# A spectral tower with token layers: wider weight tiles in the mode mix, the input loaded earlier, token pieces in other slots

## The chip, the cores and the metric

One core of a Trainium2 chip runs the kernel. The time is device time in microseconds for one execution of the whole program. Everything is in float32.

## The reference, cut to what matters

The input is 64 images of 64 x 64 pixels with 3 channels. A tower of four spectral layers turns each into 64 rows of 64 numbers. Those rows then go through a small attention and a memory layer that gathers keys and values from a table.

```python
h = layer_norm(x @ fc0_w + fc0_b, ln0_g, ln0_b)
for i in range(LAYERS):                          # 4 layers, width 32
    x_ft = jnp.fft.rfft2(h)
    out_ft[:, :, :M1, :M2]  = einsum('bixy,ioxy->boxy', x_ft[:, :, :M1, :M2], w1)    # "the mix", 12 x 12 modes
    out_ft[:, :, -M1:, :M2] = einsum('bixy,ioxy->boxy', x_ft[:, :, -M1:, :M2], w2)
    h = layer_norm(irfft2(out_ft) + conv1x1(h), ...)   # gelu but in the last layer
h = fc3(gelu(fc2(gelu(fc1(h)))))                 # one number per pixel
h = layernorm(h + attention(h))                  # relu attention, causal
# memory layer: per token and head, 16 of 64 x 64 key pairs by two top-16 and one more top-16
k = einsum('bnhk,bnhkd->bnhd', kv_scores, keys_table[ind])
v = einsum('bnhk,bnhkd->bnhd', kv_scores, values_table[ind])
h = layernorm(h + softmax_attention(q, k, v) @ Wo)
```

## The kernel before

The 64 images are taken in 8 **groups** of 8 images. A group holds two **quads** of four images, whose 32 channels each fill the 128 partitions. A group passes five **stages**: four spectral layers and a last stage with the three dense layers (fc1, fc2, fc3). The buffer `h` holds the pixels between stages, channels on partitions.

A spectral layer has two parts. Its **steps** are 16 steps of 512 pixels, laid over each other in 25 slots (`STEP_SLOTS`): TensorE makes y (L273 in the first layer, L281 and L282 in the others), ScalarE squares and copies it (L491, L494), VectorE sums the squares (L618), computes the inverse root once every four steps (L636 to L642) and scales (L649), TensorE transposes (L294), ScalarE writes `h` (L501), TensorE transposes again (L301), VectorE copies (L657), TensorE makes the row transform (L310). The last nine slots, the drain, have no new step. Then come the **mode steps**: f3 (L405), mix (L422), ts (L434), hi (L444) and t3 (L456). Each makes 6 or 8 PSUM banks of results. Even banks are read by ScalarE, odd ones by VectorE. Each engine has two banks in turn, and TensorE waits for the bank two back in the same engine's pair.

The **mix** multiplies 288 modes, each by its own complex 32 x 32 weights. Before, one chunk is 12 modes and one bank; for each mode TensorE makes real and imaginary part as an accumulated pair, on four blocks of 32 partitions: 96 calls a chunk, 576 a layer. A float32 call shows in the trace as two MATMUL and two LDWEIGHTS. The weights come in six pieces into three buffers (`wm`); piece k + 3 is loaded once chunk k is done. `xs` and `m2`, the mix's input and output, lie in `xg`, which also receives the input pixels of a group.

The **token work** (class `Ffn`) of a group's 512 rows is cut into 4 tiles of 128 rows. Per tile there is a row load (`hin`), a selection (`PRE`: `hT` to `pick2sum`, nearly all on VectorE: L1203 maxima, L1205 their places, L1207 replacement, L1259 sums of candidates, L1281 to L1286 picking), a softmax of weights (`expw` on ScalarE, L1163; `norm` on VectorE, L1293), 128 gathers on GpSimd (L1048; eight batches of 16 into two buffers), scaling of the gathered rows on ScalarE (`scale`, L1158), their sum on VectorE (`fold`, `sum`: L1302, L1308, L1312), and the attention (`POST`: `h1Tq` to `store`). A batch's buffer is gathered anew once its sum is done. Small matmuls of the token work (`JOBS`) share one PSUM bank, so each waits until the job before it was read.

All engines follow one order, written out ahead: after each slot of the tower stands a list of token events, the same on each engine (`slots`). `EVENTS` gives each event a due time in units of a tile; `slot_times` gives each slot a length, and an event goes to the slot in which its time falls. A mix of six chunks has three such slots. The work of one group's tiles runs beside the next group's tower: tile 0's selection begins at the end of the group that makes its rows. After the last group the rest runs alone.

The input of a group is loaded on SyncE's queue at the start of the group, after all row stores of the group before.

## Time and profile before

| | us |
|---|---|
| median of three runs | 7188.04 |
| lowest, highest | 7183.36, 7193.13 |
| the profiled run | 7203.6 |
| its span in the profile | 7201.7 |

| engine | busy us | share of the span |
|---|---|---|
| TensorE matmuls | 4954.2 | 69% |
| TensorE weight loads | 3883.9 | 54% |
| VectorE | 4194.6 | 58% |
| ScalarE | 3650.3 | 51% |
| GpSimd | 4079.4 | 57% |

The shares are means over stages with different limits. The first tenth of the span has no gathers, the last tenth has little but gathers. In the chain that ended last, TensorE has 37% of the span, VectorE 21%, "issue" (an engine that waits for nothing the profile shows) 18% and GpSimd 12%.

### The profile page before, as it was taken

What the parts mean: (1) busy time and instruction counts of PE and PEld (TensorE: products, weight loads), DVE (VectorE), ACT (ScalarE), POOL (GpSimd) and SP (SyncE); (2) the same over time, 40 slices, a digit from 0 to 9 for tenths busy, and PEclk for the clock granted to TensorE, in tenths of its full rate; (3) what the DMA queues carried; (4) which work ended last, traced back from release to release, by engine and by line L of the source; (5) the groups of instructions that cost most, each with busy time, mean ns of one, the idle gap of its engine ahead of it and who ended that gap; (6) DMA issues with size and microseconds to landing.
All of it is one profiled execution on the core that took longest, in us unless ns stands there. A gap on an engine that the chain in (4) does not pass through costs nothing.

```text
span 7201.7 us, 169674 instructions
## 1 busy us (share of the span) xinstructions
PE 4954.2 (69%) x62188; PEld 3883.9 (54%) x62188; DVE 4194.6 (58%) x14117; ACT 3650.3 (51%) x8988; POOL 4079.4 (57%) x4100
## 2 busy tenths in 40 slices
PE   8787777777776777767777777767778677771111
PEld 7764666366664666456663666636665566631111
DVE  4346666666665665566665656666665656654431
ACT  4345544645565555645446445565556454572322
POOL 0002666656665665746666466656666466666775
PEclk9897877868886787867778687877888677785555
DMA  1001222111221111112121111211121122211111
GB/s 38 22 15 27 60 64 58 45 51 56 59 58 46 55 56 55 54 41 58 56 62 45 49 56 55 60 47 56 56 58 54 42 58 58 62 43 45 51 52 41
DMA packets 181053, 364.88 MB, mean 51 GB/s; under 512 B 87424, under 2 KB 89472, under 8 KB 179840
## 3 DMA queue, kind: packets, MB, share of 16 engines
q0 software_dynamic: 131072, 268.70, 13.5%
q1 hardware_dynamic: 49104, 84.75, 3.9%
q8 instruction: 518, 8.49, 0.5%
q14 instruction: 359, 2.94, 0.1%
HBM read 351.06 MB, written 2.10 MB: 49 GB/s over the span
## 4 chain that ended last, share of the span: by engine, by line
PE 37%; DVE 21%; issue 18%; POOL 12%; ACT 8%; DMA 2%; SPq 1%; DVEq 1%; ACTq 0%; POOLq 0%
POOL ffn L1048 12%; PE psum L422 8%; PE psum L310 4%; PE psum L294 2%; PE psum L405 2%; PE psum L342 2%; DVE ffn L1205 2%; PE psum L281 2%; DVE ffn L1308 2%; DVE pl L657 2%; PE psum L282 2%; PE psum L273 2%; ACT ffn L1158 2%; PE psum L434 2%; DVE yz L649 2%
## 5 line engine op out<-in xcount | busy, mean ns | idle before, releaser
L1048 POOL DMA_INDIRECT ffn<-in_kv,ffn x4096 | 4079.2, 996 | 3077.2 <-issue 1878.9
L1158 ACT ACTIVATE ffn<-ffn 128x128 f32<-128x128 f32 x4096 | 1296.0, 392 | 620.7 <-DMA ffn<-in_kv,ffn 620.0
L422 PE MATMUL psum<-xg,wm 32*32 32x16 f32 x36864 | 568.3, 207 | 458.8 <-issue 424.2
L422 PEld LDWEIGHTS psum<-xg,wm 32*32 32x32 f32 x36864 | 530.1, 145 | 502.1 <-issue 495.1
L618 DVE TENSOR_REDUCE ssq<-sq 128x16 f32<-128x512 f32 x640 | 437.2, 684 | 495.3 <-ACT yz L494 446.4
L281 PEld LDWEIGHTS psum<-wconv,h 128*128 128x128 f32 x4096 | 556.9, 208 | 286.4 <-ACT yz L494 200.4
L491 ACT ACTIVATE sq<-psum 128x512 f32<-128x512 f32 x640 | 379.6, 593 | 629.9 <-PE psum L282 229.0
L281 PE MATMUL psum<-wconv,h 128*128 128x128 f32 x4096 | 614.0, 297 | 121.2 <-ACT yz L494 120.8
L294 PE MATMUL psum<-cst,yz 128*128 128x128 f32 x2560 | 455.2, 306 | 290.2 <-DVE yz L649 231.1
L294 PEld LDWEIGHTS psum<-cst,yz 128*128 128x128 f32 x2560 | 320.7, 155 | 596.7 <-DVE yz L649 336.0
L310 PE MATMUL psum<-cst,pl 128*128 128x96 f32 x4096 | 617.7, 303 | 19.2 <-DVE pl L657 18.5
L310 PEld LDWEIGHTS psum<-cst,pl 128*128 128x128 f32 x4096 | 588.1, 222 | 23.6 <-issue 16.0
L282 PE MATMUL psum<-xg,cst 96*128 96x512 f32 x1024 | 559.6, 629 | 0.0
L710 DVE COPY xg<-psum 128x192 f32<-128x192 f32 x96 | 46.1, 481 | 792.2 <-PE psum L422 768.5
L1302 DVE TENSOR_TENSOR ffn<-ffn 128x1024 f32<-128x1024 f32 x256 | 312.1, 1219 | 313.5 <-ACT ffn L1158 310.9
L501 ACT ACTIVATE h<-psum,lnc 128x512 f32<-128x512 f32 x512 | 397.5, 776 | 107.7 <-PE psum L294 105.4
L649 DVE TENSOR_TENSOR yz<-yz,rs 128x512 f32<-128x512 f32 x640 | 438.0, 684 | 3.3
L1140 ACT ACTIVATE ffn<-psum 128x512 f32<-128x512 f32 (+1 forms) x352 | 167.2, 475 | 493.9 <-PE psum L1086 110.1
L657 DVE COPY pl<-psum 128x512 f32<-128x512 f32 x512 | 349.5, 685 | 111.3 <-PE psum L310 107.4
L568 ACT ACTIVATE xg<-psum 128x192 f32<-128x192 f32 x96 | 47.3, 493 | 684.1 <-PE psum L422 669.4
L494 ACT ACTIVATE yz<-psum 128x512 f32<-128x512 f32 x640 | 379.1, 592 | 0.0
L301 PE MATMUL psum<-cst,h 128*128 128x128 f32 x2048 | 354.0, 301 | 18.2 <-DVE pl L657 13.8
(146 smaller groups left out, 8618.1 us busy)
## 6 DMA issues: line engine op xcount, KB each, us to landing
wm<-in_modes SPq DMA_DIRECT2D x192, 384.0 KB
ffn<-in_kv,ffn POOLq DMA_INDIRECT x4096
tower<-pl SPq DMA_DIRECT2D x512, 2.0 KB
xg<-in_x SPq DMA_DIRECT2D x16, 192.0 KB
ffn<-in_consts SPq DMA_DIRECT2D x1, 1497.0 KB, 11.6
ffn<-tower SPq DMA_DIRECT2D x32, 32.0 KB
out<-ffn SPq DMA_DIRECT2D x32, 32.0 KB
cst<-in_consts SPq DMA_DIRECT2D x1, 786.0 KB, 4.4
```

The costliest lines, as they stand in the source:

```text
L281: mm(y[:, j * P:(j + 1) * P], blk, w, start=(j == 0), stop=False, skip_group_check=True)
L282: last = mm(y, fwi[0:96, (r % 2) * P:(r % 2 + 1) * P], gi[0:96, at:at + BANK], start=False, stop=True, skip_group_check=True)
L294: last = nc.tensor.transpose(t_bank[:, j * P:(j + 1) * P], z[:, j * P:(j + 1) * P], ident)
L310: last = mm(a_bank[at % 2][:, j * 96:(j + 1) * 96], p[:, j * P:(j + 1) * P], fw, start=True, stop=True)
L422: last = mm(out[rows, m * 16:(m + 1) * 16], wm[rows, w0 + ri * 32:w0 + (ri + 1) * 32], xs[rows, x0 + 16 * ri:x0 + 16 * ri + 16], start=(ri ...
L491: A(sq[:, (i % 2) * BANK:(i % 2 + 1) * BANK], y, ACT.Square, scale=WIDTH ** -0.5)
L501: A(pixel_run(h, i // 8, i), t_bank.rearrange("p (j x) -> p j x", x=P), fn, scale=lnc[:, 0:1], bias=lnc[:, 1:2]).then_inc(s_h, 1)
L618: V.tensor_reduce(ssq[:, b * 64 + (i % 4) * 16:b * 64 + (i % 4 + 1) * 16], sq[:, (i % 2) * BANK:(i % 2 + 1) * BANK].rearrange("p (a c) -> ...
L649: V.tensor_tensor(z, z, r, ALU.mult).then_inc(s_z, 1)
L657: V.tensor_copy(pl[:, (i % 2) * BANK:(i % 2 + 1) * BANK], b_bank[i % 2]).then_inc(s_bD, 1)
L1048: self.nc.gpsimd.indirect_dma_start(out=self.gb[:, at:at + 128], out_offset=None, in_=self.d["kv"], in_offset=bass.IndirectOffsetOnAxis(ap ...
L1158: last = A(row, row, ACT.Identity, scale=self.wt[:, n * TOPK + k:n * TOPK + k + 1])
```

## The change

It has three parts.

1. **The mix.** For one mode TensorE now loads a weight tile of 64 columns (real and imaginary part beside each other) and multiplies it with all 32 input columns, in one call with no accumulation: 4 calls a mode, 288 a layer. That makes four products of a weight part and an input part, of which two are needed; they stand in neighbouring blocks of 32 partitions. A chunk of 12 modes now fills two banks, one for each evacuating engine, so the mix has 12 banks (`N_MIX`). Each bank is copied in four parts of 32 partitions, each picking the needed half of its columns (`mix_dst`, `mix_src`). The sum of the two products is made in ts, by a constant (`cbd2`) that adds two blocks; ts has 24 calls of 64 columns in place of 12 calls of 128. `m2` moves to `dk`. The mix has six token slots in place of three.
2. **The input.** It is loaded straight into rows 0 to 12 of `h`, quad 0 at slot 16 of the last stage of the group before, quad 1 at slot 24, each as four pieces and the row of ones. The first group's load waits for the products of the set-up, which lies in the same buffer. The memset at the start goes to `h`.
3. **The token pieces.** Gather-bound pieces (`scale`, `fold`, `sum`) are placed by a table of slot times (`TIME`), all others by a table of the room that VectorE has in a slot (`ROOM`), in which a mix slot counts 3.5, a step slot 1.0 and one with the inverse root 0.2. Orders within a tile are kept by `timetable`. The exponential and the normalisation of the weights are due earlier and apart, the attention's exponential at 1.83 tiles in place of 2.1.

```diff
-N_F3, N_MIX, N_TS, N_HI, N_T3 = 6, 6, 6, 6, 8
+N_F3, N_MIX, N_TS, N_HI, N_T3 = 6, 12, 6, 6, 8
+CHUNKS = N_MIX // 2
...
-MODE_SLOTS = {"f3": (2, 5), "mix": (1, 3, 5), "ts": (5,), "hi": (2, 5), "t3": (3, 7)}
+MODE_SLOTS = {"f3": (2, 5), "mix": (1, 3, 5, 7, 9, 11), "ts": (5,), "hi": (2, 5), "t3": (3, 7)}
...
-            sp.dma_start(xg[32 * q:32 * q + 12, 0:PX], d["x"][bass.ds(g * 24 + q * 12, 12), :]).then_inc(s_x[q], 16)
-            sp.dma_start(xg[32 * q + 12:32 * q + 13, 0:PX], d["ones"]).then_inc(s_x[q], 16)
+            for u in range(4):
+                at = slice(u * (PX // 4), (u + 1) * (PX // 4))
+                sp.dma_start(h[0:12, q * PX + u * (PX // 4):q * PX + (u + 1) * (PX // 4)],
+                             d["x"][bass.ds(g * 24 + q * 12, 12), at]).then_inc(s_x[q], 16)
+            sp.dma_start(h[12:13, q * PX:(q + 1) * PX], d["ones"]).then_inc(s_x[q], 16)
...
+                if n % 8 == 1 and n > 8 and ahead:
+                    q = n // 8 - 1
+                    sp.wait_ge(s_fc1, g * (PAIRS * 8) + 32 * (q + 1))
+                    sp.nop(nofuse=True)
+                    load_x(g + 1, q)
...
-                    for ri in range(2):
-                        for k in range(4):
-                            rows = slice(32 * k, 32 * k + 32)
-                            last = mm(out[rows, m * 16:(m + 1) * 16], wm[rows, w0 + ri * 32:w0 + (ri + 1) * 32],
-                                      xs[rows, x0 + 16 * ri:x0 + 16 * ri + 16], start=(ri == 0), stop=(ri == 1))
-                last.then_inc(full, 1)
-                if n in MODE_SLOTS["mix"]:
+                    last = []
+                    for k in (0, 2, 1, 3):
+                        rows = slice(32 * k, 32 * k + 32)
+                        out = (out0, out1)[k // 2][64 * (k % 2):64 * (k % 2) + 64, m * 32:(m + 1) * 32]
+                        last.append(mm(out, wm[rows, w0:w0 + 64], xs[rows, x0:x0 + 32], start=True, stop=True))
+                last[2].then_inc(full0, 1)
+                last[3].then_inc(full1, 1)
+                if 2 * c + 1 in MODE_SLOTS["mix"]:
...
-                for m in range(2):
-                    at = (n // 2) * 384 + (2 * (n % 2) + m) * 96
-                    last = mm(out[0:96, m * P:(m + 1) * P], m2[:, at:at + 96], cbd, start=True, stop=True)
+                for m in range(4):
+                    at = n * 384 + m * 96
+                    last = mm(out[0:96, m * 64:(m + 1) * 64], m2[:, at:at + 96], cbd2, start=True, stop=True)
...
-                V.tensor_copy(mix_dst(m2, n), mix_src(src)).then_inc(s_bD, 1)
+                for part in range(4):
+                    last = V.tensor_copy(mix_dst(m2, n, part), mix_src(src, part))
+                last.then_inc(s_bD, 1)
...
-    events += [(0.1, "expw"), (0.11, "norm")]
+    events += [(0.02, "expw"), (0.06, "norm")] if first else [(-0.17, "expw"), (-0.12, "norm")]
...
+TIME = slot_ends(3.5, 2.5, 3.5, {"f3": 3.0, "mix": 4.0, "ts": 5.0, "hi": 4.0, "t3": 4.0}, (3.0, 5.6, 3.5))
+ROOM = slot_ends(1.0, 2.0, 0.2, {"f3": 0.7, "mix": 3.5, "ts": 0.5, "hi": 0.7, "t3": 0.7}, (1.0, 1.5, 2.0))
```

TensorE's order in the mix of layer 0, in the loop over groups, before. L1108 is a token job (scores of the attention), L422 the mix; REGISTER_ALU rows compute the values that waits compare with.

```order
L1108 MATMUL psum<-ffn30,ffn31 128x128 x4
L410 REGISTER_ALU
L411 REGISTER_ALU
L398 REGISTER_ALU
L422 MATMUL psum<-xg,wm 32x16 x96
L398 REGISTER_ALU
L422 MATMUL psum<-xg,wm 32x16 x192
L413 REGISTER_ALU
L422 MATMUL psum<-xg,wm 32x16 x96
```

And in the changed kernel, where L425 is the mix, L1130 and L1144 are token jobs:

```order
L415 ISA
L400 REGISTER_ALU x2
L425 MATMUL psum<-xg,wm 64x32 x48
L1096 REGISTER_ALU
L1130 MATMUL psum<-ffn0,ffn17 128x256 x2
L425 MATMUL psum<-xg,wm 64x32 x48
L1096 REGISTER_ALU
L1144 MATMUL psum<-ffn30,ffn31 128x128 x4
L400 REGISTER_ALU x2
L425 MATMUL psum<-xg,wm 64x32 x48
```

One or two token jobs now stand between chunks of 48 calls; before, chunks were 96 calls and the same jobs stood ahead of the mix.

VectorE's order at the same place before. L710 is the evacuation of a mix bank, L1205, L1207 and L1203 are pieces of a tile's selection:

```order
L1205 MAX_INDEX ffn20<-ffn19,ffn18 128x8 x8
L1176 REGISTER_ALU
L702 REGISTER_ALU
L710 COPY xg<-psum 128x24x8
L1207 MATCH_REPLACE ffn18<-ffn19,ffn18 128x64 x8
L1176 REGISTER_ALU
L1203 MAX ffn19<-ffn18 128x8 x8
L1176 REGISTER_ALU
L702 REGISTER_ALU
L710 COPY xg<-psum 128x24x8
L1205 MAX_INDEX ffn20<-ffn19,ffn18 128x8 x8
```

And in the changed kernel, where L716 is the evacuation and L1239, L1241, L1243, L1353 and L1356 are token pieces:

```order
L707 REGISTER_ALU
L716 COPY dk<-psum 32x24x8 x4
L1267 REGISTER_ALU
L1239 MAX ffn19<-ffn18 128x8 x8
L1212 REGISTER_ALU
L707 REGISTER_ALU
L716 COPY dk<-psum 32x24x8 x4
L1350 REGISTER_ALU
L1353 TENSOR_TENSOR ffn32<-psum,ffn0 128x512
L1356 TENSOR_REDUCE ffn35<-ffn32 128x4
L1241 MAX_INDEX ffn20<-ffn19,ffn18 128x8 x8
L1212 REGISTER_ALU
```

Each evacuation is four small copies, there are six of them a mix in place of three, and between them stand whole pieces of selection and of the attention's scores that stood in the steps and the other mode steps before.

## Rows read from the trace of the kernel before

**Rows 1.** Busy time by stretch, group 0: mode phase, its mix, steps, drain.

```profile
core 0: us, PE busy (x) PEld busy (x) DVE busy (x) ACT busy (x) POOL busy (x), PEclk, DMA share, GB/s
...
82.90:135.30 52.40, 35.02 (x1280) 32.85 (x1281) 9.68 (x15) 9.89 (x18) 0.00 (x0) 0.71 0.09 26
89.50:120.30 30.80, 15.97 (x1152) 15.04 (x1152) 1.44 (x3) 1.74 (x5) 0.00 (x0) 0.56 0.14 43
138.40:184.00 45.60, 43.41 (x301) 34.84 (x300) 33.43 (x85) 28.53 (x52) 0.00 (x0) 1.00 0.08 27
184.00:199.40 15.40, 14.10 (x124) 13.34 (x122) 7.25 (x12) 8.84 (x18) 0.00 (x0) 1.00 0.00 1
```

**Rows 2.** Busy time by stretch, group 4: steps, modes, mix, four layers; last stage.

```profile
3116.40:3240.40 124.00, 98.57 (x495) 88.29 (x496) 84.13 (x254) 65.59 (x165) 55.86 (x58) 0.61 0.14 41
3240.40:3297.30 56.90, 38.49 (x1289) 35.39 (x1288) 28.57 (x152) 20.52 (x58) 29.77 (x31) 0.70 0.21 60
3248.70:3281.20 32.50, 18.25 (x1152) 16.89 (x1152) 8.33 (x63) 4.98 (x17) 14.36 (x16) 0.53 0.26 74
3297.30:3408.20 110.90, 84.16 (x509) 68.70 (x507) 78.13 (x193) 67.52 (x170) 79.79 (x78) 0.83 0.20 57
3408.20:3480.00 71.80, 47.53 (x1310) 43.73 (x1310) 28.92 (x140) 21.84 (x58) 32.06 (x34) 0.64 0.18 51
3420.20:3456.20 36.00, 19.65 (x1160) 18.25 (x1160) 10.19 (x58) 4.98 (x17) 14.26 (x16) 0.51 0.22 65
3480.00:3578.70 98.70, 76.11 (x464) 61.13 (x463) 78.80 (x238) 63.17 (x160) 73.92 (x72) 0.88 0.21 60
3578.70:3654.60 75.90, 56.89 (x1342) 51.00 (x1342) 25.23 (x91) 25.12 (x68) 32.74 (x34) 0.62 0.17 48
3595.90:3630.40 34.50, 21.70 (x1169) 19.93 (x1168) 6.54 (x22) 4.81 (x15) 9.72 (x11) 0.50 0.21 59
3654.60:3746.40 91.80, 73.58 (x455) 59.74 (x453) 83.18 (x312) 58.43 (x141) 67.95 (x67) 0.89 0.21 61
3746.40:3809.90 63.50, 45.02 (x1326) 41.98 (x1326) 21.85 (x34) 26.61 (x77) 36.77 (x38) 0.68 0.21 60
3753.20:3792.30 39.10, 22.87 (x1173) 21.16 (x1173) 8.12 (x13) 10.90 (x38) 23.70 (x24) 0.53 0.27 76
3809.90:3966.90 157.00, 110.19 (x597) 46.13 (x596) 94.10 (x355) 106.30 (x231) 102.99 (x104) 0.90 0.19 50
```

**Rows 3.** Timeline of TensorE, first mix: start, length, line, count, idle before.

```profile
89.50 2.25 PE L422 MATMUL psum<-xg,wm 32*32 32x16 f32 x243 [0.98 <-DVE xg L708]
93.81 1.90 PE L422 MATMUL psum<-xg,wm 32*32 32x16 f32 x128 [2.05 <-issue]
```

**Rows 4.** Busy time by stretch, where group 4 begins.

```profile
3109.00:3115.00 6.00, 0.00 (x0) 0.00 (x0) 3.07 (x32) 0.00 (x0) 1.46 (x2) 0.50 0.60 101
3115.00:3121.00 6.00, 4.58 (x19) 4.13 (x20) 1.35 (x8) 2.47 (x8) 0.00 (x0) 0.50 0.06 9
...
3163.00:3169.00 6.00, 6.00 (x27) 5.27 (x25) 2.98 (x6) 3.30 (x8) 4.47 (x6) 0.50 0.22 57
```

**Rows 5.** Who waited for whom, 3116 to 3240: us, times, longest.

```profile
PE psum L273 <- DMA xg<-in_ones: 24.0, 1, 24.0
```

**Rows 6.** Timeline of VectorE, one mix evacuation and what follows it.

```profile
2763.63 0.48 DVE L710 COPY xg<-psum 128x192 f32<-128x192 f32 x1 [9.23 <-PE psum L422]
2763.97 1.20 DVE L1302 TENSOR_TENSOR ffn<-ffn 128x1024 f32<-128x1024 f32 x1
```

**Rows 7.** Timeline of VectorE, eight maxima of one piece.

```profile
2791.35 1.09 DVE L1203 MAX8 ffn<-ffn 128x8 f32<-128x64 f32 x8
```

**Rows 8.** Groups by line and form, index search.

```profile
L1205 DVE FIND_INDEX8 ffn<-ffn 128x8 uint32<-128x64 f32 x1024 | 201.8, 218 | 0.0
```

**Rows 9.** Who waited for whom, whole span.

```profile
DVE ffn L1293 <- ACT ffn L1163: 113.5, 23, 12.7
```

**Rows 10.** Busy time by stretch, the gathers after the last group.

```profile
6503.00:7158.30 655.30, 95.85 (x338) 72.83 (x338) 234.54 (x961) 193.53 (x622) 498.14 (x512) 0.50 0.19 52
```

137 lines of the change are left out of this document (75 added, 62 removed).

## The prediction

> **What bounds the kernel now.** I read the busy shares first, then busy time by stretch, then the waits. No engine fills the span: TensorE has 69%, VectorE 58%, so the limit changes with the stage and I cut the trace into stages. Group 0 carries almost no token work and shows the tower alone. One of its mode phases lasts 52.4 us, and its mix takes 30.8 of them, with TensorE busy for 16.0, VectorE for 1.4 and ScalarE for 1.7 [rows 1]. The timeline of that mix says why: 243 matmuls run in 2.25 us, then TensorE idles 2.05 us although nothing holds it ("issue"), runs 128 in 1.90, idles again, and so on [rows 3]. So a matmul takes 9.3 ns in the first burst and 14.8 in the second, but from 91.75 to 120.3 the other 909 take 28.5 us, 31.4 ns each. The mix is paced by the supply of instructions, not by the array. The granted clock meanwhile falls to the lower level (0.56 on average) because TensorE sits idle [rows 1].
>
> Group 4 is the steady case [rows 2]. Its 850.5 us are: steps of four layers 124.0 + 110.9 + 98.7 + 91.8 = 425.4; mode phases 56.9 + 71.8 + 75.9 + 63.5 = 268.1, of which mix 32.5 + 36.0 + 34.5 + 39.1 = 142.1; last stage 157.0. The steps take 61.0 in the clean part of group 0 (45.6 for the first sixteen, 15.4 for the nine drain slots) [rows 1], so token work costs about 180 us there. VectorE explains it: it is busy for 83.2 of 91.8 us in the fourth layer, and for 78 to 84 in the others, against 28.6, 28.9, 25.2 and 21.9 in the mode phases [rows 2]. VectorE is full in the steps and nearly idle in the mix, which waits for TensorE's instructions. GpSimd's gathers are no bound yet: after the last group, where little holds them, 512 of them take 655 us [rows 10], and a group lasts 850.
>
> **The mix in group 0.** 1152 matmuls become 576 (288 calls), and as many weight loads. If supply stays the limit, the first 243 take twice 9.3 ns each for twice the columns, 4.5 us, and the other 333 take 31.4 ns, 10.5 us: 15 us in place of 30.8. Bounds: 12.5 if supply runs on under the longer bursts, 30.8 if each new matmul costs twice an old one in all. I take 15, since the idle in rows 3 is the part that halves. Four layers: -63 us. The step behind it (ts) now has 24 matmul records more, each with half the columns. A matmul of the steps costs 144 ns (43.41 us by 301) [rows 1], so the bounds are 0 and 3.5 us a layer; I take 1.5, +6. The first input load now waits for the set-up products, since it lands in their buffer: between 0 and the 24 us of rows 5, I take +4. Group 0: -53.
>
> TensorE's page in the Trainium skill, "TensorE: Matmul & The Clock Gate", section "LDWEIGHTS (loading the stationary operand)", says that a weight load takes its columns divided by 1.2, in ns, whatever its rows. By that rule, as an estimate, 1152 loads of 32 columns take 30.7 us and 576 loads of 64 columns take 30.7 us too: the mix would not move. The bursts of rows 3 speak against it as the limit here.
>
> **The mix in groups 1 to 7.** Here what hides under TensorE today is the next limit. The evacuation of each pair of banks was one copy and is now four on 32 partitions each, with the same 192 elements per partition; ScalarE and VectorE each make 24 in place of 3. On VectorE such a copy lasts 0.48 us and lets the next instruction start after 0.34 [rows 6]. Per layer that is 24 x 0.34 = 8.2 us in place of 1.0 (at the full 0.48: 11.5; if fewer partitions made it cheaper, down to some 6). ScalarE bears about the same and is busy for only 5 to 11 us of each mix [rows 2], so it follows. Then the token pieces: the order of the change puts far more of them between these copies. In layer 0 they are 4 rounds of maxima at 1.09 [rows 7], 3 index searches at 8 x 0.218 = 1.74 [rows 8], 2 replacements like them, a pair of candidate sums (21 small adds, about 4.6), a masked score (1.4) and one complete fold and sum (1.20 [rows 6] + 1.4): 21 us. Priced the same way the other layers get 20, 14 and 11: 66 us in all, against 27.4 today (busy time of VectorE in the four mixes, less 1.44 each [rows 1, 2]). With 4 x 8.2 for copies this is 99 us, so VectorE, not TensorE, sets the mix; for replies between the engines and the edges I add 11: 110 us, 4.6 for each of 24 slots, in place of 142. That is -32 a group. Bounds: 90 (no replies, cheap copies) and 142 (no gain).
>
> **The other mode steps.** f3, ts, hi and t3 take 268.1 - 142.1 = 126.0 us a group; in group 0 they take 21.6 a layer, 86 in all [rows 1, 2]. Most pieces leave them (VectorE does about 38 us of them there now, by the same subtraction of busy times, and will do about 13), so of 40 us excess 26 go and 6 come back with the ts matmuls: 106, -20 a group.
>
> **The steps.** The pieces that leave the mode steps go to the mix; the sum of pieces in the step slots stays at about 112 us a group. Inside a layer they move from the first sixteen slots (83 to 61) to the nine drain slots (29 to 52), where VectorE is busy for 7.3 of 15.4 us in group 0, against 33.4 of 45.6 [rows 1]. Since VectorE is the bound in both, this frees little. What does shrink is waiting: the normalisation of weights stood right behind its exponential and waited for ScalarE 113.5 us in 23 long cases, 4.9 each [rows 9]; it now stands one or more slots later. Four times 4.9 would be 20 a group; but exponentials and transposes of the attention now enter layers 2 and 3, whose steps were free of them. I take -12, from bounds -60 (of the 101 us in which VectorE idles in the steps, 425.4 - 324.2 [rows 2], more than half goes) and +10.
>
> **The input load.** TensorE waits 24.0 us for it at the start of a group [rows 5], and now it will not, since the load goes to h during the last stage. But VectorE works on the next tile's selection nearly throughout that wait. It is free for 2.9 and 4.65 us only, in the two stretches around the arrival [rows 4]. So the wait is worth 7.5 us, at seven boundaries: -53. Its cover is VectorE; were that gone, it would be 24. The five DMAs per half that SyncE issues stand between row stores and wait for products made slots before.
>
> **Sum.** The profiled run took 7203.6 us. Group 0 -53; boundaries -53; mix 7 x -32 = -224; other mode steps 7 x -20 = -140; steps 7 x -12 = -84. Together -554: 7203.6 - 554 = 6650. The gathers behind the last group (655 us, nothing hides them) stay. The profiled run lies 15.6 above the median of the runs shown, so the forecast is 6635.
>
> **Rivals.** (B) The waits inside the steps go as well, because each slot now holds fewer jobs that answer each other. Then the steps give 60 in place of 12: 7 x 48 = 336 more, 6299. Speaks for it: 101 us of idle VectorE; against: TensorE sits at the lower clock there and is itself full (6.00 of 6 us, clock 0.50) [rows 4]. The gathers' floor (655 and a start) would not yet stop it: a group of 850 - 79 - 48 = 723. (C) The array takes as long for 576 wide tiles as for 1152 narrow ones. Group 0 loses 63, the others 7 x 32: 6922. Against it stand the idle stretches of rows 3. This is where the skill's rule above would lead. (D) Supply improves, but the copies cost their full 0.48 us and replies take the rest, so that the mix stays at 142 in groups 1 to 7: 6635 + 224 = 6859. (E) Slower than before: every mix slot now holds jobs passed from TensorE to ScalarE to VectorE, and VectorE, in order, waits for each reply as it did in rows 9, 4.9 us. A slot then costs 4.6 + 4.9 = 9.5, the mix 228 and the run 6635 + 7 x 118 = 7461. It turns the result once a slot takes more than 4.6 + (7188 - 6635) / (7 x 24) = 7.9 us. Against it: TensorE can run two chunks ahead, and most slots put a job's reader one slot behind it.
>
> **Numbers.** Forecast 0.55, B 0.17, C 0.10, D 0.10, E 0.08. The range goes from B to C, 6300 to 6940: it leaves out E and the half of B that goes further. A measurement of this kernel tells apart about 0.2%. Faster 0.91, same 0.01, slower 0.08.
>
> **What would show it.** Group 0's mix near 15 us with fewer idle stretches, or near 31 (C). In group 4 a mix of 25 to 31 us in layers 0 and 1 with VectorE busy for over 85%; busy shares near 50% with waits on ScalarE or TensorE would be E. Steps at 100 to 110 us; below 95 throughout is B. No wait for the input, and a boundary that is shorter by far less than 24 us. GpSimd's idle time shrinks from about 195 us a group (850 less 655) to about 115. The forecast is wrong most easily in the copies' price and in the steps, which I move by only 3% though their order changes most.

## The result: faster, by half of what was forecast

| | before | after |
|---|---|---|
| median of four runs, us | 7190.59 | 6919.1 |
| lowest, highest | 7183.36, 7202.9 | 6909.8, 6928.18 |
| the profiled span | 7201.7 | 6915.3 |

The ratio is 0.9621, with a 95% interval of 0.9602 to 0.9640. The kernel gained 272 us by the medians. The forecast was 553 us, so the sign and the range held (6300 to 6940), and the size did not.

The page after, TensorE's busy time, the chain that ended last by engine, and the mix with its copies (busy us, mean ns, idle before):

```profile
PE 4916.3 (71%) x44522; PEld 3840.7 (56%) x44522; DVE 4543.7 (66%) x14790; ACT 3998.5 (58%) x9660; POOL 4080.6 (59%) x4100
...
PE 33%; DVE 27%; issue 14%; POOL 14%; ACT 11%; DMA 1%; DVEq 1%; ACTq 0%; SPq 0%; POOLq 0%
...
L425 PE MATMUL psum<-xg,wm 32*64 32x32 f32 x18432 | 487.6, 277 | 82.8 <-DVE dk L716 47.4
...
L572 ACT ACTIVATE dk<-psum 32x192 f32<-32x192 f32 x768 | 373.3, 486 | 223.2 <-PE psum L425 198.9
...
L716 DVE COPY dk<-psum 32x192 f32<-32x192 f32 x768 | 366.9, 478 | 158.9 <-PE psum L425 122.7
```

The narrow mix on the page before:

```profile
L422 PE MATMUL psum<-xg,wm 32*32 32x16 f32 x36864 | 568.3, 207 | 458.8 <-issue 424.2
```

VectorE's share of the chain rose from 21% to 27%, TensorE's fell from 37% to 33% and "issue" from 18% to 14%. The mix no longer waits much for instructions: TensorE's idle time ahead of its matmuls fell from 458.8 to 82.8 us, and its busy time only from 568.3 to 487.6. The copies now stand in the chain, and one of them costs 478 ns on VectorE and 486 on ScalarE.

Busy time by stretch in group 0 (its mix, ts and hi; these answer to [rows 1]):

```profile
core 0: us, PE busy (x) PEld busy (x) DVE busy (x) ACT busy (x) POOL busy (x), PEclk, DMA share, GB/s
87.50:104.90 17.40, 12.54 (x576) 11.98 (x576) 11.49 (x24) 12.05 (x26) 0.00 (x0) 0.70 0.25 72
104.90:113.40 8.50, 7.91 (x48) 7.77 (x49) 1.26 (x3) 1.14 (x3) 0.00 (x0) 0.50 0.00 0
113.40:122.10 8.70, 7.79 (x24) 6.14 (x24) 2.39 (x3) 2.42 (x3) 0.00 (x0) 0.72 0.01 2
```

The same ts and hi before:

```profile
120.30:125.40 5.10, 4.53 (x24) 4.35 (x24) 1.26 (x3) 1.14 (x3) 0.00 (x0) 0.65 0.00 0
125.40:131.80 6.40, 5.42 (x24) 4.50 (x25) 2.39 (x3) 2.42 (x3) 0.00 (x0) 1.00 0.01 3
```

Where no token work disturbs it, the mix fell from 30.8 to 17.4 us, but ts and hi together rose from 11.5 to 17.2. TensorE is at its lower level (0.50) throughout ts. Before, it had partly recovered there (0.65), and ran all of hi at full speed (1.00).

Busy time by stretch in group 4, in the order of [rows 2] but with ts of the first layer as third row and without the mode phases: steps and mix of four layers, then the last stage.

```profile
2975.90:3092.30 116.40, 79.36 (x467) 70.86 (x467) 89.69 (x317) 60.58 (x147) 52.41 (x53) 0.70 0.15 43
3099.20:3133.10 33.90, 18.90 (x588) 17.51 (x588) 31.83 (x159) 18.98 (x47) 23.84 (x26) 0.53 0.30 85
3133.10:3141.60 8.50, 7.94 (x48) 7.76 (x48) 3.73 (x28) 2.30 (x7) 6.37 (x8) 0.50 0.21 56
3153.60:3256.40 102.80, 75.67 (x502) 62.40 (x500) 74.05 (x167) 63.46 (x164) 57.28 (x57) 0.87 0.17 49
3264.00:3301.10 37.10, 24.34 (x604) 21.45 (x604) 28.30 (x138) 20.08 (x49) 28.22 (x30) 0.52 0.31 86
3323.00:3416.20 93.20, 73.56 (x489) 60.21 (x487) 79.80 (x221) 63.94 (x161) 64.95 (x59) 0.91 0.20 56
3424.60:3460.40 35.80, 24.01 (x608) 21.24 (x608) 21.48 (x84) 22.07 (x57) 27.27 (x29) 0.56 0.31 88
3480.40:3568.20 87.80, 71.11 (x479) 57.68 (x477) 79.33 (x278) 64.89 (x162) 67.38 (x68) 0.94 0.22 64
3575.10:3600.40 25.30, 19.46 (x592) 18.74 (x592) 21.37 (x47) 18.52 (x46) 16.95 (x16) 0.52 0.33 93
3619.40:3773.90 154.50, 120.73 (x616) 51.47 (x614) 81.23 (x248) 110.97 (x246) 100.09 (x103) 0.90 0.17 47
```

To read more than one group, I cut the span where each kind of TensorE matmul begins and took the means of groups 2 to 6, in us:

| part of a group | before | after | difference | forecast |
|---|---|---|---|---|
| steps, four layers | 423.7 | 403.3 | -20.4 | -12 |
| mix, four layers | 138.8 | 132.1 | -6.7 | -32 |
| f3, ts, hi, t3, four layers | 122.3 | 111.5 | -10.8 | -20 |
| last stage, up to the next group's first matmul | 158.5 | 155.8 | -2.7 | -7.5 |
| group | 843.3 | 802.8 | -40.5 | -71.5 |

Group 0 fell from 620.2 to 573.9 us, by 46. Group 1 fell by only 10.5, and group 7 with the tail by 28.5. With five groups at 40.5 and 1.0 more at the start, that is the 286 us between the two spans.

The VectorE and TensorE rows of the first mix in group 4:

```profile
3099.23 1.80 PE L425 MATMUL psum<-xg,wm 32*64 32x32 f32 x96 [1.32 <-DVE xg L713]
...
3100.51 1.22 DVE L1338 TENSOR_TENSOR ffn<-ffn 128x1024 f32<-128x1024 f32 x1
...
3102.50 2.79 PE L425 MATMUL psum<-xg,wm 32*64 32x32 f32 x96
...
3103.16 1.95 DVE L716 COPY dk<-psum 32x192 f32<-32x192 f32 x4
...
3105.14 1.11 DVE L1239 MAX8 ffn<-ffn 128x8 f32<-128x64 f32 x8
...
3106.43 1.96 DVE L716 COPY dk<-psum 32x192 f32<-32x192 f32 x4 [0.18 <-DVE ffn L1239]
```

A round of four copies holds VectorE for 1.96 us, 0.49 from start to start. Pieces of selection and of a sum stand between them, as the order said they would. The first mix of group 0:

```profile
87.45 3.00 PE L425 MATMUL psum<-xg,wm 32*64 32x32 f32 x192 [0.98 <-DVE xg L713]
...
96.34 3.63 PE L425 MATMUL psum<-xg,wm 32*64 32x32 f32 x126 [0.91 <-issue]
```

A pair of one weight load and its matmul takes, with the narrow ones from [rows 3]:

| granted clock of the stretch | narrow pair | wide pair |
|---|---|---|
| 1.00 | 9.3 ns (243 in 2.25 us) | 15.6 ns (192 in 3.00 us) |
| 0.50 | 14.8 ns (128 in 1.90 us) | 28.8 ns (126 in 3.63 us) |

At the lower of the two levels (0.50) one wide pair costs TensorE as much as two narrow ones. In the four mixes of group 0 its busy time fell only from 64.6 to 55.3 us, but its idle time from 60.6 to 16.8. So rival C was nearly right that the array needs as long for the wide tiles, and wrong that this sets the mix: what went is the idle time. The Trainium skill's rule on weight loads ("TensorE: Matmul & The Clock Gate", section "LDWEIGHTS (loading the stationary operand)") would give 96 loads of 64 columns, one after another, 5.1 us as an estimate. The row at 3099.23 shows 96 wide pairs in 1.80 us, so in this trace their times do not add up in that way.

### The profile page after: what moved, and what is told of

It reads as the page before. It is cut to its first block, busy times and chain, and to the rows that moved or that the text cites. A ratio compares the mean times of both kernels' runs of the same rounds, so it can differ in the third digit from the quotient of the medians.

```text
span 6915.3 us, 135962 instructions
## 1 busy us (share of the span) xinstructions
PE 4916.3 (71%) x44522; PEld 3840.7 (56%) x44522; DVE 4543.7 (66%) x14790; ACT 3998.5 (58%) x9660; POOL 4080.6 (59%) x4100
## 4 chain that ended last, share of the span: by engine, by line
PE 33%; DVE 27%; issue 14%; POOL 14%; ACT 11%; DMA 1%; DVEq 1%; ACTq 0%; SPq 0%; POOLq 0%
POOL ffn L1084 14%; PE psum L437 4%; PE psum L312 3%; DVE dk L716 3%; PE psum L425 3%; DVE ffn L1241 3%; PE psum L344 3%; PE psum L296 2%; PE psum L283 2%; ACT ffn L1194 2%; PE psum L447 2%; PE psum L407 2%; PE psum L284 2%; DVE ffn L1344 2%; DVE ffn L1320 2%
## 5 line engine op out<-in xcount | busy, mean ns | idle before, releaser
L1194 ACT ACTIVATE ffn<-ffn 128x128 f32<-128x128 f32 x4096 | 1300.0, 393 | 823.3 <-DMA ffn<-in_kv,ffn 819.5
L283 PEld LDWEIGHTS psum<-wconv,h 128*128 128x128 f32 x4096 | 532.2, 201 | 238.4 <-ACT yz L497 165.8
L283 PE MATMUL psum<-wconv,h 128*128 128x128 f32 x4096 | 591.0, 290 | 77.6 <-ACT yz L497 75.0
L312 PE MATMUL psum<-cst,pl 128*128 128x96 f32 x4096 | 578.3, 290 | 1.0 <-DVE pl L662 0.9
L312 PEld LDWEIGHTS psum<-cst,pl 128*128 128x128 f32 x4096 | 549.1, 209 | 5.3 <-issue 3.3
L425 PE MATMUL psum<-xg,wm 32*64 32x32 f32 x18432 | 487.6, 277 | 82.8 <-DVE dk L716 47.4
L284 PE MATMUL psum<-xg,cst 96*128 96x512 f32 x1024 | 543.6, 613 | 0.0
L425 PEld LDWEIGHTS psum<-xg,wm 32*64 32x64 f32 x18432 | 469.1, 204 | 120.6 <-issue 118.6
L572 ACT ACTIVATE dk<-psum 32x192 f32<-32x192 f32 x768 | 373.3, 486 | 223.2 <-PE psum L425 198.9
L716 DVE COPY dk<-psum 32x192 f32<-32x192 f32 x768 | 366.9, 478 | 158.9 <-PE psum L425 122.7
L504 ACT ACTIVATE h<-psum,lnc 128x512 f32<-128x512 f32 x512 | 397.6, 777 | 70.0 <-PE psum L296 66.5
L437 PE MATMUL psum<-cst,dk 128*96 128x64 f32 x1536 | 253.7, 368 | 162.7 <-DVE dk L716 132.3
```

The source lines that it names most:

```text
L283: mm(y[:, j * P:(j + 1) * P], blk, w, start=(j == 0), stop=False, skip_group_check=True)
L284: last = mm(y, fwi[0:96, (r % 2) * P:(r % 2 + 1) * P], gi[0:96, at:at + BANK], start=False, stop=True, skip_group_check=True)
L312: last = mm(a_bank[at % 2][:, j * 96:(j + 1) * 96], p[:, j * P:(j + 1) * P], fw, start=True, stop=True)
L425: last.append(mm(out, wm[rows, w0:w0 + 64], xs[rows, x0:x0 + 32], start=True, stop=True))
L437: last = mm(out[0:96, m * 64:(m + 1) * 64], m2[:, at:at + 96], cbd2, start=True, stop=True)
L504: A(pixel_run(h, i // 8, i), t_bank.rearrange("p (j x) -> p j x", x=P), fn, scale=lnc[:, 0:1], bias=lnc[:, 1:2]).then_inc(s_h, 1)
```

## Experiments

Each ratio is to the kernel before on the same chip. The means per group are made as in the table above.

### Which part of the change gives what

Three kernels, each with one or two of the three parts. First, the old mix with the new input load and the new places of the token pieces:

```diff
-N_F3, N_MIX, N_TS, N_HI, N_T3 = 6, 12, 6, 6, 8
+N_F3, N_MIX, N_TS, N_HI, N_T3 = 6, 6, 6, 6, 8
...
-                        last.append(mm(out, wm[rows, w0:w0 + 64], xs[rows, x0:x0 + 32], start=True, stop=True))
+                            last = mm(out[rows, m * 16:(m + 1) * 16], wm[rows, w0 + ri * 32:w0 + (ri + 1) * 32],
+                                      xs[rows, x0 + 16 * ri:x0 + 16 * ri + 16], start=(ri == 0), stop=(ri == 1))
```

> The change without its first part: the mix with 32-column weight tiles, one evacuation copy a bank and three token slots, while the earlier input load and the new placing stay (a mix slot counts twice in both tables). Theory A: in groups 1 to 7 the mix of the change is bound by VectorE, whose 24 small copies cost 0.49 us each, so the wide tiles give something in group 0 alone (mix 31 in place of 18 us, four times, less what ts and hi then take less); groups 1 to 7 stay at 803 +- 10 us. Then 6960 us, 6930 to 7010. Theory B: the wide tiles give in every group, and something else ate the rest of the forecast gain; then the mix grows by 10 us a layer and more: above 7100 us.

Measured: 7103.23 us, ratio 0.9839 (0.9806 to 0.9873). That is on the side of theory B: the wide tiles give something in every group. Second, the new mix and input load with the old due times and the one old table of slots:

```diff
-    events += [(0.02, "expw"), (0.06, "norm")] if first else [(-0.17, "expw"), (-0.12, "norm")]
+    events += [(0.1, "expw"), (0.11, "norm")]
...
-def slot_ends(per_step, per_drain, rsqrt, modes, last):
+def slot_times():
+    steps = [3.5] * STEPS + [2.5] * LAG_W
+    modes = [2.5 if name == "mix" else 5.0 for name in MODE_SLOTS for _ in MODE_SLOTS[name]]
```

> The change without its third part: wide tiles and earlier input load, the token pieces placed as before (the mix's 15 units of slot time spread over six slots). Theory A: VectorE leaves the mix again, so a mix is its 12 us of copies, some 7 us of pieces and edges, 20 to 23 us in place of 33; the other mode steps and the steps go back to 126 + 8 and 424 us a group. Group about 795 us, total near 6870 us: the third part gave nothing. Theory B: the new placing is what made steps and mode steps shorter, and without it nothing offsets: group about 830 us, total 7100 us or more.

Measured: 6999.4 us, ratio 0.9697 (0.9665 to 0.9729), between the two theories: a mix takes 26 us, not 20 to 23, and the steps are as long as in theory A. Third, the new input load alone:

```diff
-            sp.dma_start(xg[32 * q:32 * q + 12, 0:PX], d["x"][bass.ds(g * 24 + q * 12, 12), :]).then_inc(s_x[q], 16)
+                sp.dma_start(h[0:12, q * PX + u * (PX // 4):q * PX + (u + 1) * (PX // 4)],
+                             d["x"][bass.ds(g * 24 + q * 12, 12), at]).then_inc(s_x[q], 16)
...
+                    sp.wait_ge(s_fc1, g * (PAIRS * 8) + 32 * (q + 1))
+                    load_x(g + 1, q)
```

> The earlier input load alone; mix and placing as before. Both theories: TensorE's wait of 24 us at each of seven boundaries goes, but VectorE's selection work covers all but 7.5 us of it: 7190 - 53 = 7137 us. If the wait were on the path in full: 7020 us. If nothing: 7190 us.

Measured: 7209.75 us, ratio 0.9988 (0.9970 to 1.0006), which can't be told from no change and excludes the 53 us that both theories expected. Side by side, in us a group:

| | steps | mix | f3, ts, hi, t3 | last | group | group 0 |
|---|---|---|---|---|---|---|
| before | 423.7 | 138.8 | 122.3 | 158.5 | 843.3 | 620.2 |
| input alone | 431.3 | 140.3 | 120.6 | 148.2 | 840.4 | 611.3 |
| input and mix | 424.8 | 103.6 | 141.4 | 149.0 | 818.9 | 577.5 |
| input and places | 401.0 | 156.5 | 109.8 | 157.4 | 824.7 | 615.2 |
| all three (after) | 403.3 | 132.1 | 111.5 | 155.8 | 802.8 | 573.9 |

The load for itself takes 10.3 us out of the last stage. The steps give 7.6 back, all of it in the first layer (121.4 to 129.2 us). In no group but the first does TensorE still wait for the load, but its first matmuls of a group still wait. The two largest entries of that line are:

```profile
PE psum L279 <- issue: 55.9, 5, 11.9
...
PE psum L279 <- ACT yz L500: 44.7, 9, 6.9
```

So TensorE stands for 7.0 to 11.9 us at each group's start where it stood for 18.5 to 24.0 us before. For groups 3 to 7 the trace names nothing that it waits for, for groups 1 and 2 VectorE's copy of the last stage's result. That fits the prediction's cover by VectorE. What remains is 2.9 us a group by the two profiles, and at most 3 a boundary by the interval of the ratio (0.3% of 7215 us over seven boundaries), not 7.5.

By the profiles the mix part is worth 21.5 us a group (840.4 - 818.9) and the places 15.7 (840.4 - 824.7); together that would be 37.2, and 37.6 are measured. Whole runs say it less neatly: against the input alone the mix part gives 2.9 points of the ratio, the places 1.5, and both 3.7, so they may overlap by 0.7. Neither hides the other. Each gives with one hand and takes with the other. With the narrow tiles gone the mix falls by 36.7, while the other mode steps rise by 20.8. The new places take 21.5 from the steps and 29.9 from the other mode steps, and put 28.5 into the mix and 6.8 into the last stage (the row "all three" against "input and mix").

### The price of the copies

In place of four copies of 32 partitions, one of 128, with the same 192 elements in a partition. It takes the wrong half of the columns for two of the four blocks, so the output isn't the reference's.

```diff
-                for part in range(4):
-                    last = V.tensor_copy(mix_dst(m2, n, part), mix_src(src, part))
-                last.then_inc(s_bD, 1)
+                V.tensor_copy(mix_dst(m2, n), mix_src(src)).then_inc(s_bD, 1)
```

> The change with one copy of 128 partitions for each mix bank in place of four of 32 (it takes the same half of the columns for all partitions, so half of the products that ts sums are the wrong ones; the work behind it is the same). VectorE and ScalarE lose 18 copies each a mix. Theory A (VectorE bounds the mix): at 0.49 us a copy 8.8 us a layer go where VectorE is busy throughout, some 30 us a group, and 2 to 3 us a layer in group 0: 6690 us, 6650 to 6740. Theory C (the gathers pace the groups, so that a cheaper mix comes back as a wait for rows): less than 10 us a group, 6850 us or more.

Measured: 6777.66 us, ratio 0.9391 (0.9359 to 0.9423), in the direction of theory A and short of its 30 us a group. The four mixes of group 4 (columns as above):

```profile
3050.30:3077.10 26.80, 20.16 (x589) 18.41 (x589) 22.65 (x143) 9.04 (x29) 20.43 (x20) 0.52 0.36 96
3209.50:3237.70 28.20, 23.73 (x605) 21.03 (x605) 19.52 (x122) 10.34 (x31) 21.65 (x22) 0.54 0.36 96
3363.80:3392.30 28.50, 24.70 (x608) 21.64 (x608) 12.47 (x66) 11.82 (x38) 21.49 (x24) 0.53 0.36 97
3508.20:3530.00 21.80, 19.95 (x593) 19.24 (x593) 12.20 (x29) 8.35 (x27) 17.23 (x16) 0.51 0.41 108
```

VectorE's busy time there falls from 103.0 to 66.8 us, the stretch from 132.1 to 105.3, and GpSimd and TensorE now fill it better. The mean group falls by 20.7 us (782.1 against 802.8): the four-way copy costs half as much as the whole change gained, and six tenths by the ratios (2.3 points of 3.8). In group 0 a mix gains only 1.5 us (66.3 for the four in place of 72.1). TensorE is busy for 19.95 of 21.8 us in the last mix at the lower level, so there it is the next limit.

The 0.49 us from copy to copy is also more than the 0.34 of [rows 6]. One idea was that two copies into the same columns of a buffer hold each other up. This kernel puts each part at other columns (and so computes something else):

```diff
-    pair, k12 = n // 4 * 2 + n % 2, n // 2 % 2
+    pair, k12 = (n // 4 * 2 + n % 2 + part) % 6, n // 2 % 2
```

> The change with the four copies of a mix bank written to four different 384-column blocks of the buffer in place of one and the same block (ts then sums wrong products; counts, sizes and strides stay). In the change a copy starts 0.49 us after the copy ahead of it, while other instructions follow a copy after 0.34. Theory H: consecutive copies wait for each other because they write the same columns; then the spacing falls to 0.34 us, VectorE's and ScalarE's share of a mix by 3.6 us a layer, and the run to about 6860 us. Theory I: a copy of 192 strided elements simply occupies the engine for 0.49 us when another copy out of PSUM follows; spacing and time stay as they are in the change (0.962 of before).

Measured: 6929.86 us in one run, 7228.5 before beside it. Four copies still take 1.96 us, and the mixes 132.6 us a group (132.1 in the change). The idea falls, and why a copy behind a copy does not overlap stays open.

Could the load be shared? ScalarE was less busy in the four mixes (79.7 us against 103.0), so this kernel gives it two of VectorE's four parts:

```diff
+                act.wait_ge(s_bF, bb + B_MIX + n // 2 + 1)
+                for part in (2, 3):
+                    half = A(mix_dst(m2, n + 1, part), mix_src(b_bank[(B_MIX + n // 2) % 2], part), ACT.Identity)
+                half.then_inc(s_bH, 1)
...
-                for part in range(4):
+                for part in (0, 1):
```

> The change with two of the four copies of each of VectorE's mix banks made by ScalarE (with a semaphore of its own that TensorE waits for). VectorE has 12 copies a mix, ScalarE 36. Theory A (VectorE's own work sets the mix of layers 0, 1 and 3, ScalarE is busy 19 to 22 of 34 us): VectorE loses 5.9 us a mix, ScalarE rises to 25 to 28, mixes shorten by 3 to 5 us in those layers, about 10 to 15 us a group: ratio to before 0.950, 0.944 to 0.958. In group 0, where both engines keep pace now, a mix gets longer by about 5 us. Theory J: the mix is paced by replies between the engines; then more work on ScalarE lengthens it: ratio 0.962 or more.

Measured: 6893.75 us, ratio 0.9541 (0.9516 to 0.9567), as theory A had it. The mix falls by 5.2 us a group (132.1 to 126.9), and group 0 pays 15.9 for it, since there ScalarE becomes the slowest: it is busy for 18.0 of the 20.5 us of the first mix (83.3 us for four mixes against 72.1).

### A wait that the change brought with it

The steps gained 20 us, but the waits showed that something new stood in them. Who waited for whom, whole span of after (us, times, longest):

```profile
ACT ffn L1194 <- DMA ffn<-in_kv,ffn: 819.5, 253, 16.2
POOL ffn L1084 <- DVE ffn L1325: 670.7, 28, 58.7
...
ACT ffn L1199 <- DVE ffn L1304: 90.6, 9, 13.5
PE psum L275 <- ACT yz L497: 90.0, 7, 13.8
...
DVE ffn L1329 <- ACT ffn L1199: 17.6, 3, 5.9
```

The first of these rows in the kernel before:

```profile
ACT ffn L1158 <- DMA ffn<-in_kv,ffn: 620.0, 225, 6.1
```

ScalarE waited for gathered rows up to 6.1 us then and waits up to 16.2 now. The third and fourth row are new (before, they were 3.8 and 3.9 us): at the start of a group ScalarE comes to a tile's exponential (L1199) before VectorE has made what it needs (L1304, the differences from the largest score). In the change `sub` and `expw` share slot 1 of layer 0's steps; before they stood in slots 0 and 4.

```profile
2983.35 1.28 ACT L1199 ACT_TABLE_LOAD   x1
2996.38 0.31 ACT L1199 ACTIVATE ffn<-ffn 128x128 f32<-128x128 f32 x1 [11.75 <-DVE ffn L1304]
```

TensorE's matmuls of the first steps (L275) wait behind it, 90.0 us at seven group starts, 12.9 each. This wait stands some 23 us behind the first matmul of a group, which waits for only 2.6 to 3.6 us in groups 3 to 7. In layer 1 of the same group, VectorE writes a tile's last places (L1325):

```profile
3223.21 0.23 DVE L1325 CAST ffn<-ffn 128x128 uint32<-128x128 f32 x1
```

GpSimd in the same view:

```profile
3224.28 0.95 POOL L1084 DMA_INDIRECT ffn<-in_kv,ffn  x1 [27.27 <-DVE ffn L1325]
```

And ScalarE:

```profile
3215.03 0.60 ACT L522 ACTIVATE dk<-psum 128x512 f32<-128x512 f32 x1 [0.26 <-PE psum L323]
3230.58 1.28 ACT L1194 ACTIVATE ffn<-ffn 128x128 f32<-128x128 f32 x4 [14.96 <-DMA ffn<-in_kv,ffn]
3235.46 1.28 ACT L1194 ACTIVATE ffn<-ffn 128x128 f32<-128x128 f32 x4 [3.60 <-DMA ffn<-in_kv,ffn]
3236.64 0.76 ACT L504 ACTIVATE h<-psum,lnc 128x512 f32<-128x512 f32 x1
```

GpSimd gathers the first row 0.8 us after the places are there, 27.27 us after its last gather, and a batch of 16 takes 20. But ScalarE was already at the first scaling of that tile (L1194). It stood for 14.96 and 3.60 us, with the tower's own work (L504) queued behind it. The two tables do this (tiles are counted 0 to 3). `scale` goes by `TIME`, the selection by `ROOM`, and `timetable` only sees to it that a tile's `scale` is in no earlier slot than its last selection piece. In the change the last piece of tile 1 and its first `scale` share slot 16 of layer 1's steps. In the kernel before they were four slots apart (10 and 14). For tile 0 the distance fell from four slots to two (3 and 7, now 5 and 7). A slot is about 4 us (403.3 us for 100), the gather of a batch 20.

Three kernels bear on that. First, only the selection of a group's first tile ends earlier (start and end of the selection, in tiles before the gathers):

```diff
-    start, end = (-0.15, 0.08) if first else (-0.85, 0.08)
+    start, end = (-0.22, 0.0) if first else (-0.85, 0.08)
```

> The change with the selection of each group's first tile 0.08 of a tile earlier: its pieces run from slot 17 of the last stage to slot 25 in place of slot 20 to slot 5 of the next group's steps. In the change GpSimd waits 57 us at a boundary for that tile's places (37 before), ScalarE waits up to 16 us for rows there, and VectorE is busy for only 81 of the last stage's 154 us. Theory K (the boundary's wait for rows holds the tower): GpSimd's wait falls to about 35 us, ScalarE's waits for rows by some 15 us a group, and with 17 us of VectorE work out of the first layer's steps a group shortens by 15 to 25 us: ratio 0.945, 0.938 to 0.952. Theory L (that wait lies beside a tower that is bound by VectorE): last stage longer by what the first steps lose: within 5 us a group, ratio 0.957 to 0.965.

Measured: 6783.5 us, ratio 0.9385 (0.9360 to 0.9411). This is at the better edge of theory K's band. The steps of the first layer fall from 117.0 to 94.0 us. Then all tiles:

```diff
-    start, end = (-0.15, 0.08) if first else (-0.85, 0.08)
+    start, end = (-0.24, -0.02) if first else (-0.98, -0.06)
```

> The change with the selection of all tiles earlier: first tile of a group at -0.24 to -0.02 of a tile in place of -0.15 to 0.08, the others at -0.98 to -0.06 in place of -0.85 to 0.08; nothing else. In the change tile 1's places are ready in slot 16 of the second layer, the slot in which ScalarE already scales the first gathered rows; before they were ready four slots earlier. GpSimd waits 57, 27, 13 and 5 us at the four tile boundaries of a group. Theory K (the rows come too late for the slots that consume them, and in-order ScalarE holds the tower for them): beyond the run with the first tile alone earlier (0.9385) another 10 to 20 us a group go, ratio 0.925, 0.918 to 0.932; GpSimd's waits for places fall below 15 us a boundary but the first, ScalarE's waits for rows below 550 us. Theory L (only the first tile's boundary mattered): 0.936 to 0.941.

Measured: 6729.9 us, ratio 0.9300 (0.9274 to 0.9326), within theory K's band. Its longest waits of these two engines:

```profile
POOL ffn L1084 <- DVE ffn L1348: 782.7, 112, 33.5
ACT ffn L1194 <- DMA ffn<-in_kv,ffn: 562.7, 200, 5.0
```

GpSimd's wait for late places (L1325) is gone from the list, as is ScalarE's at L1199. In tile 1 the last selection piece now stands in slot 5 and the first `scale` in 14. GpSimd waits for free buffers (L1348) instead, and ScalarE's waits for rows end at 5.0 us. The steps give 41 us a group against before, in place of 20. Means of groups 2 to 6, in us a group:

| | before | after | first tile earlier | all tiles earlier |
|---|---|---|---|---|
| steps of layer 0 | 121.4 | 117.0 | 94.0 | 100.4 |
| in them: ScalarE waits for rows | 0.4 | 15.3 | 0.0 | 0.0 |
| in them: ScalarE waits at the exponential | 0.0 | 11.1 | 0.0 | 0.0 |
| in them: VectorE busy | 84.3 | 90.5 | 73.5 | 75.6 |
| steps of layer 1 | 111.5 | 103.2 | 104.9 | 95.3 |
| in them: ScalarE waits for rows | 18.6 | 19.3 | 19.3 | 0.0 |
| last stage | 158.5 | 155.8 | 162.5 | 160.4 |
| group | 843.3 | 802.8 | 787.1 | 782.4 |

Most of the gain is the first tile's: 15.7 of 20.4 us a group here, 2.4 of 3.2 points of the ratio. It is also the tile whose waits in layer 0 are new. But the first tile's run moves two things at once. The waits go, and 17.0 us of VectorE's work leave the steps of layer 0 for the last stage, which has room and grows by only 6.7 us. How much of the 23.0 us is the one and how much the other is not shown. In layer 1 the sum of the waits was hardly larger than before, only its pieces were longer. Third, the other way: more room is put into the last stage and less into the mix, which I had expected to help.

```diff
-ROOM = slot_ends(1.0, 2.0, 0.2, {"f3": 0.7, "mix": 3.5, "ts": 0.5, "hi": 0.7, "t3": 0.7}, (1.0, 1.5, 2.0))
+ROOM = slot_ends(1.0, 2.0, 0.2, {"f3": 0.7, "mix": 2.0, "ts": 0.5, "hi": 0.7, "t3": 0.7}, (1.5, 2.5, 2.5))
```

> The change with the table of room altered: a mix slot counts 2.0 in place of 3.5, the last stage's slots 1.5, 2.5, 2.5 in place of 1.0, 1.5, 2.0, so that about 13 of the 66 us of pieces leave the four mixes. Theory A (a piece costs its time wherever VectorE is full): mixes 12 us shorter a group, the slots that take the pieces longer by about as much, since they are full too: within 5 us a group, ratio 0.957 to 0.967. If the mix is the costlier place (it waits for replies there), 10 us a group less: ratio 0.952.

Measured: 7328.92 us, ratio 1.0150 (1.0123 to 1.0178), slower than the kernel before. Both theories missed. The waits say why:

```profile
POOL ffn L1084 <- DVE ffn L1325: 1294.5, 28, 71.4
ACT ffn L1194 <- DMA ffn<-in_kv,ffn: 1180.6, 350, 16.9
...
PE psum L283 <- ACT yz L497: 313.0, 70, 36.7
...
ACT ffn L1199 <- DVE ffn L1304: 129.2, 22, 16.4
```

The last stage grew to 194.4 us, with the new pieces in it. Because the slots' ends are cumulative sums, the other room moves the selections against `TIME`: in this kernel the last selection piece and the first `scale` share a slot in all of tiles 1 to 3. This run shows best that late rows hold the tower. The last stage grew by 38.6 us although VectorE is busy there for only 5.5 us more (81.3 to 86.8), while ScalarE's waits for rows in it rose from 0.0 to 28.2. GpSimd's waits for late places doubled (670.7 to 1294.5 us), and the last row tells of the same wait at L1199. I had weighed room on VectorE alone and not the distance to the gathers.

### How the parts stand once that wait is gone

The old mix, with the earlier selection:

```diff
-    start, end = (-0.15, 0.08) if first else (-0.85, 0.08)
+    start, end = (-0.24, -0.02) if first else (-0.98, -0.06)
...
-N_F3, N_MIX, N_TS, N_HI, N_T3 = 6, 12, 6, 6, 8
+N_F3, N_MIX, N_TS, N_HI, N_T3 = 6, 6, 6, 6, 8
```

> All selections earlier, input load and placing of the change, but the old mix (32-column tiles, one copy a bank, three slots). The wide tiles were worth 2.2% with the selection late (0.984 to 0.962). Theory A (their worth is group 0's 13 us a layer and what VectorE leaves of it later): again 2 to 2.5%, ratio 0.947, 0.940 to 0.955. Theory M (late rows hid part of their worth): 3% or more, ratio 0.956 or above.

Measured: 6901.31 us, ratio 0.9530 (0.9496 to 0.9565). The wide tiles are worth 0.9530 - 0.9300 = 2.3 points again, as they were before (0.9839 - 0.9621 = 2.2), as theory A had it: within these intervals the late rows hid nothing of their worth.

Both improvements together, the earlier selection and the shared copies:

```diff
-    start, end = (-0.15, 0.08) if first else (-0.85, 0.08)
+    start, end = (-0.24, -0.02) if first else (-0.98, -0.06)
...
-                for part in range(4):
+                for part in (0, 1):
```

> All selections earlier, as in the run beside it, and two of the four copies of VectorE's mix banks on ScalarE. If both effects stand side by side (sharing gave 0.8% alone): ratio 0.917, 0.910 to 0.925. If ScalarE, freed of waits for rows, was the only one to have room for copies because it waited: no gain over the run beside it.

Measured: 6712.78 us, ratio 0.9280 (0.9258 to 0.9302). That is not told apart from 0.9300, and misses the 0.917 expected of two gains side by side. Why the shared copies give nothing more here is not shown. Both beat the change, and the one that only moves two pairs of numbers is the simpler.

Last, the reason that the prediction gave for shorter steps: the division of the weights no longer stands right behind its exponential. Here it does again, on top of the earlier selection:

```diff
-    events += [(0.02, "expw"), (0.06, "norm")] if first else [(-0.17, "expw"), (-0.12, "norm")]
+    events += [(0.02, "expw"), (0.021, "norm")] if first else [(-0.17, "expw"), (-0.169, "norm")]
```

> The kernel of e_early_all with one thing put back: the division of a tile's routing weights by their sum (VectorE) stands again in the slot of its exponential (ScalarE), as in the kernel before, so that VectorE asks for the result at once. Theory N (the reason given in the prediction for the shorter steps: this division waits in VectorE's row for ScalarE; in the kernel before its waits with an entry of their own are 113.5 us in 23, mean 4.9, in the change 17.6 in 3): such waits come back at 3 to 5 us a tile, 12 to 20 us a group, nearly all in the wide steps and the last stage, which makes the ratio to the kernel before 0.942 to 0.949 in place of the 0.930 of e_early_all. Rival (absorbed): VectorE's row has room there, and what it loses in one slot it makes up before the next long wait; then the ratio stays within 0.3% of e_early_all, 0.927 to 0.933, and the shorter steps of the change have another source.

Measured: 6783.08 us, ratio 0.9413 (0.9365 to 0.9461). The wait is back, 3.0 us each time:

```profile
DVE ffn L1329 <- ACT ffn L1199: 71.8, 24, 8.3
```

In the run with the earlier selection alone this entry was 13.7 us in 3. The ratio lies just under theory N's band, its interval reaches into it, and all of it lies above the rival's. The size is less certain. The two profiles differ by 28.3 us (6782.5 against 6754.2), 4 us a group, but the one at 6754.2 is that kernel's slowest of four executions. The ratios differ by 1.1 points, 12 us a group, and the waits that came back are 8. So the reason is real and worth 4 to 12 us a group. The prediction had 20 for it, and -12 for the steps in all.

## Why the prediction was right in sign and wrong in size

**What bounds the kernel.** That TensorE's idle time in the narrow mix goes with the count of instructions is borne out: in group 0 the mix fell from 30.8 to 17.4 us, where 15 was forecast, and C (no gain at all in group 0's mixes) is refuted. What supplies the instructions, and why it pauses, no run takes apart. The price inside the 15 was near by luck. It took 31.4 ns for a wide pair at the lower clock, as if supply still set the pace. By the table above the pair itself takes 28.8 ns there, and TensorE is busy for 55.3 of the 72.1 us, so the wide mix of group 0 is mostly bound by TensorE at the lower clock. Group 0 with its boundary gave 46 us where 60 were forecast (53 and 7.5). Its four mixes gave 53 of 63 (125.2 to 72.1 us). The other mode steps took 22 back (86.7 to 108.8) where +6 was forecast: 5.5 us a layer, with the lower clock now reaching through ts into hi. The last stage, with the wait for the input, gave 12.3 (149.0 to 136.7), and the start took 1.0 where +4 was forecast.

**The mix in groups 1 to 7 is the term that failed.** Forecast was 110 us a group, a gain of 32, and it takes 132, a gain of 6.7: 25 of the 31 us a group that are missing in all. VectorE's busy time is nearly the forecast one, 103 against 99, with other parts: 96 copies at 0.48 are 46 us in place of 33, and the pieces are 57 in place of 66. I had priced a copy by [rows 6], where something other than a copy follows, and kept the full 0.48 for the upper bound. The step from 99 to 110, "replies and edges", was the larger miss: 29 us, not 11. The prediction gives no working for its 11. So D was right in its price of a copy and right that replies take more, though the mix did not stay at 142. In layer 0 VectorE sets the mix as forecast (busy for 31.8 of 33.9 us). In layer 2 the mix takes 35.8 us with VectorE busy for only 21.5, as E would have it: the chain there passes between the mix's matmuls (36%), the copies on both engines (21%) and token matmuls (L1125 and L1130, 11%), and TensorE stands for 1.3 to 3.1 us at a time for ScalarE's or VectorE's reply. E as a whole is out, since the mix did not get longer than before.

**The other mode steps** gave 10.8 of 20, and the missing part is ts and hi again: the table's "input and mix" row shows +20.8 from the new mix (ts 14.9, hi 5.0), where I had put +6. The prediction priced the added ts matmuls by one of the steps at a clock of 1.00 and left out what a lower clock does to them and to hi. In group 0, hi has the same 24 matmuls before and after and they take 5.42 us at 1.00 and 7.79 at 0.72, so 2.4 us a layer are clock alone. For ts the nearest row at a low clock is layer 1 of group 4 before, where the 24 old matmuls take 5.43 us at 0.54. As an estimate from that, of the 3.4 us that ts gained in busy time (4.53 to 7.91) some 2.5 are the doubled count and 0.9 the clock.

**The steps** gave 20.4, more than the 12 forecast, but for other reasons. The normalisation is worth 4 to 12. B (60 us less in the steps) did not come. The prediction moved pieces from step to drain and held that this frees little. It looked only at how much work stands in a slot and never at what a later selection does to the gathers. "GpSimd's gathers are no bound yet" was true of their sum and wrong of their timing: in order, ScalarE stands up to 16 us at a tile's first rows and holds the tower. With the selection moved earlier, and VectorE's work with it into the last stage, the steps give 41 and the run 7.0%. That this is close to the 7.7% forecast for the change itself is chance: the mix still takes 129 us there, not 110. Two errors stand in the sum, one of each sign.

**The input.** The wait for the load went and was worth 2.9 us a group where 7.5 was forecast, and whole runs do not tell it from nothing. In the change itself another wait of 12.9 us came near it, which no rival named: the exponential at the group's start. Its order was there to see, `expw` due at 0.02 tiles, right behind the `sub` that it needs (0.018). What this wait costs by itself no run shows.

**The rivals' sums.** The group of 723 us in B, and the 115 us of idle GpSimd, take 79 us off a group. The parts named add up to 71.5, so it should be 731 and 124. The 731 still lies above the 655 of the gathers, and nothing else hangs on either. The measured 6919 lies next to the 6922 of C and not far from the 6859 of D. For C that is chance, as its mechanism would have left group 0's mixes as they were.

## What to carry to other kernels

When an order is built from two tables, check for each product how many slots lie between the engine that makes it and the one that needs it, with the gather between them included; work that fits a slot can still come too late. A wait that you remove is worth little when the engine that covers it is full, and the same engine is then late for the next one. Price small copies at their full length when they stand behind each other, and give the term for replies between engines a row of its own, since here it was the largest miss. And read the busy time of TensorE beside its granted clock: halving the count of instructions removed its idle time, and what is left runs at the lower level.
